# Rotary attention: the causal mask added by VectorE in the row-maximum instruction instead of by a TensorE product

## The edit

The mask product goes. A tile `later` of 128 x 512 in SBUF holds zeros in its first 384 columns and the mask in its last 128. VectorE adds the last `keys` columns of it to the score tile, negates the sum, writes it back over the scores in PSUM, and takes the minimum of the row in the same instruction. The casts of mask and identity to bf16 go, and one memset comes. The second attention, which has no mask, stays as it was.

```diff
-            def cast_masks():
-                dve.wait_ge(masks_loaded, 16)
-                nc.vector.tensor_copy(maskb[:], maskf[:])
-                nc.vector.tensor_copy(identb[:], ident[:]).then_inc(masks_ready, 1)
+            def clear_mask():
+                nc.vector.memset(later[:, 0:(T - 1) * P], 0.0).then_inc(mask_cleared, 1)

             def largest(b, g, j, t):
                 n = (g * GH + j) * T + t
                 dve.wait_ge(s_ready, b * 64 + n + 1)
                 keys = P * (t + 1) if causal else S
+                if causal:
+
+                    if b == n == 0:
+                        dve.wait_ge(masks_loaded, 16)
+                        dve.wait_ge(mask_cleared, 1)
+                    scores = bank("s", b, n)[:, 0:keys]
+                    nc.vector.tensor_tensor_reduce(scores, scores, later[:, T * P - keys:], -1.0, HIGHEST, ALU.add, ALU.min,
+                                                   nm[:, g, j * T + t:j * T + t + 1]).then_inc(s_used, 1)
+                    return
                 nc.vector.tensor_reduce(nm[:, g, j * T + t:j * T + t + 1], bank("s", b, n)[:, 0:keys], AXX, ALU.max,
                                         negate=True).then_inc(s_used, 1)
...
             def score(b, g, j, t):
                 n = (g * GH + j) * T + t
-                if causal and b == n == 0:
-                    pe.wait_ge(masks_ready, 1)
...
-                last = nc.tensor.matmul(out[:, 0:keys], qst[0:KS, g, j, t * P:(t + 1) * P], kst[0:KS, g, j, 0:keys],
-                                        start=True, stop=not causal)
-                if causal:
-                    last = nc.tensor.matmul(out[:, keys - P:keys], identb[:], maskb[:], start=False, stop=True)
-                last.then_inc(s_ready, 1)
+                nc.tensor.matmul(out[:, 0:keys], qst[0:KS, g, j, t * P:(t + 1) * P], kst[0:KS, g, j, 0:keys],
+                                 start=True, stop=True).then_inc(s_ready, 1)
```

More of the change, by code:

```diff
@@ L731, in _ @@
                     behind.offsets(1)
-                    behind.cast_masks()
+                    behind.clear_mask()
             def spread2(g):
@@ L940 @@
 PoolSteps = namedtuple("PoolSteps", "inverse_root turn halves_of halves_of_context set_half clear_stacks guard_of_ones")
-VectorSteps = namedtuple("VectorSteps", "moments offsets rotate keep_values largest cut_guard cast_masks")
+HIGHEST = 3.0e38
+VectorSteps = namedtuple("VectorSteps", "moments offsets rotate keep_values largest cut_guard clear_mask")
 ScalarSteps = namedtuple("ScalarSteps", "normalise keep_turned keep_rotated keep_projected keep_context keep_values")
@@ L1027, in attention_layer @@
             rounded, cutb = sb("rounded", [P, GH * T], BF16), sb("cutb", [P, 32], BF16)
-            maskf, maskb, identb = sb("maskf", [P, P]), sb("maskb", [P, P], BF16), sb("identb", [P, P], BF16)
+            later = sb("later", [P, T * P])
         wq, wk, wv = held.wq, held.wk, held.wv
@@ L1047, in attention_layer @@
         loaded, out_loaded, k_clear, half_ready = sem("loaded"), sem("out_loaded"), sem("k_clear"), sem("half_ready")
-        q_clear, init, masks_loaded, masks_ready, masked = sem("q_clear"), sem("init"), sem("masks_loaded"), sem("masks_ready"), sem("masked")
+        q_clear, init, masks_loaded, mask_cleared, masked = sem("q_clear"), sem("init"), sem("masks_loaded"), sem("mask_cleared"), sem("masked")
         stack = [sem(f"stack_loaded{g}") for g in range(NG)]
@@ L1151, in load_inputs @@
                 if causal:
-                    sp.dma_start(maskf[:], consts["causal"]).then_inc(masks_loaded, 16)
+                    sp.dma_start(later[:, (T - 1) * P:], consts["causal"]).then_inc(masks_loaded, 16)
             def fill_stacks():
@@ L1313, in cut_guard @@
                     nc.vector.transpose(cutT[:].bitcast(F32), cut[:].rearrange("p h n -> p (h n)").bitcast(F32)).then_inc(mT_ready, 1)
-            return VectorSteps(moments, offsets, rotate, keep_values, largest, cut_guard, cast_masks)
+            return VectorSteps(moments, offsets, rotate, keep_values, largest, cut_guard, clear_mask)
         def on_scalar(act):
@@ L1660, in _ @@
             ch.start(0)
-            moments, offsets, rotate, keep_values, largest, cut_guard, cast_masks = on_vector(dve, ch)
+            moments, offsets, rotate, keep_values, largest, cut_guard, clear_mask = on_vector(dve, ch)
             def heads(a, hf):
```

## The program it belongs to

```python
scores = jnp.einsum('bqhd,bkhd->bhqk', q, k) * scale
causal = jnp.tril(jnp.ones((S, S), dtype=bool))
scores = jnp.where(causal[None, None], scores, -jnp.inf)
attn = jax.nn.softmax(scores, axis=-1)
ctx = jnp.einsum('bhqk,bkhd->bqhd', attn, v).reshape(B, S, E)
```

## The kernel as it stood

| what | before |
|---|---|
| median of 3 runs | 1730.06 us |
| profiled execution, its span | 1735.91 us, 1734.2 us |
| PE busy, whole span | 1486.5 us (86%) |
| DVE busy, whole span | 1226.5 us (71%) |
| row maxima `rope_nm` (L1274) | 496 x 481 ns = 222.8 us + 16 in the lead |
| mask products (L1443) | 496 x 224 ns = 110.7 us |

### Its profile

The page is one execution under the profiler, slowest core; times in us unless marked ns, Lnnn a source line. Parts: engine busy times, 40 slices in busy tenths (PEclk is TensorE's granted clock), DMA queues, the critical chain, the costliest instruction groups (busy, mean ns, idle before and its releaser), DMA issues. The chain is left out here.

```text
span 1734.2 us, 27058 instructions
## 1 busy us (share of the span) xinstructions
PE 1486.5 (86%) x8781; PEld 867.2 (50%) x8787; DVE 1226.5 (71%) x3338; ACT 1044.9 (60%) x1817; POOL 816.4 (47%) x935
## 2 busy tenths in 40 slices
PE   3888888659999999677849999999999769999993
PEld 1445455424444444243324555555555347888872
DVE  1656667567888888357767887887798247677667
ACT  2454455526666666424635677777768666887874
POOL 2235533745666664325662022212204455788866
PEclk8889989859999999879957999999999869999996
DMA  6800000222222221000054544344433014444413
GB/s 214 296 6 1 1 1 1 56 66 76 75 76 72 75 76 39 1 17 1 9 117 117 138 125 125 84 131 124 122 90 82 26 52 122 138 144 147 129 40 129
DMA packets 98220, 144.79 MB, mean 83 GB/s; under 512 B 32514, under 2 KB 65411, under 8 KB 95504
## 3 DMA queue, kind: packets, MB, share of 16 engines
q1 hardware_dynamic: 93088, 134.59, 27.2%
q0 software_dynamic: 4992, 8.48, 1.4%
HBM read 104.92 MB, written 57.22 MB: 93 GB/s over the span
## 5 line engine op out<-in xcount | busy, mean ns | idle before, releaser
L1274 DVE TENSOR_REDUCE ctx_nm<-ctx_s 128x1 f32<-128x512 f32 x496 | 327.2, 683 | 70.3 <-PE ctx_s L1440 68.4
L1274 DVE TENSOR_REDUCE rope_nm<-rope_s 128x1 f32<-128x128 f32 x496 | 222.8, 481 | 60.2 <-PE rope_s L1443 58.5
L1849 ACT ACTIVATE rope_probs<-rope_st 128x1024 f32<-128x1024 f32 (+1 forms) x256 | 171.2, 702 | 126.7 <-PE rope_st L1999 125.4
L1849 ACT ACTIVATE ctx_probs<-ctx_st 128x1024 f32<-128x1024 f32 x192 | 190.2, 1022 | 63.1 <-PE ctx_st L1999 59.5
L1440 PE MATMUL ctx_s<-att_kst,att_qst 96*128 96x512 f32 x496 | 213.1, 456 | 15.2 <-PEq L120 7.7
L1440 PE MATMUL rope_s<-att_kst,att_qst 96*128 96x128 bf16 x496 | 146.0, 310 | 26.9 <-DMA att_kst<-rope_halves 13.8
L1999 PE MATMUL ctx_st<-att_qst,att_kst 98*128 98x512 f32 x512 | 166.2, 408 | 0.8 <-ACT ctx_probs L1849 0.7
L1440 PEld LDWEIGHTS ctx_s<-att_kst,att_qst 96*128 96x128 f32 x496 | 96.0, 194 | 131.1 <-issue 58.4
L1583 POOL TENSOR_SCALAR_AFFINE_SELECT rope_probs<-rope_probs 128x256 f32<-128x256 f32 x256 | 98.1, 409 | 103.2 <-ACT rope_probs L1849 103.0
L2015 PE MATMUL ctx_out<-ctx_probs,att_vaug 128*32 128x512 f32 x768 | 137.7, 619 | 0.6 <-ACT mo_we L1856 0.6
L3326 DVE TENSOR_TENSOR sw_hf<-sw_silu,sw_u 128x512 f32<-128x512 f32 x93 | 63.9, 687 | 75.8 <-ACT sw_silu L3078 69.3
(11 more groups left out here) (495 smaller groups left out, 3591.0 us busy)
## 6 DMA issues: line engine op xcount, KB each, us to landing
sw_raw<-in_L_ffn_all SPq DMA_DIRECT2D x25, 768.0 KB
sw_xs<-in_pad SPq DMA_DIRECT2D x65, 260.0 KB, 9.3
ctx_halves<-att_qk SPq DMA_DIRECT2D x24, 512.0 KB, 5.9
att_qst<-ctx_contexts SPq DMA_DIRECT2D x32, 384.0 KB
att_kst<-ctx_contexts SPq DMA_DIRECT2D x32, 384.0 KB
rope_halves<-att_qk SPq DMA_DIRECT2D x32, 256.0 KB, 3.2
att_qst<-rope_halves SPq DMA_DIRECT2D x32, 192.0 KB, 3.0
att_kst<-rope_halves SPq DMA_DIRECT2D x32, 192.0 KB, 3.2
```

The source lines that it names most:

```text
L1274: nc.vector.tensor_reduce(nm[:, g, j * T + t:j * T + t + 1], bank("s", b, n)[:, 0:keys], AXX, ALU.max, negate=True).then_inc(s_used, 1)
L1849: nc.scalar.activation(prob(n // GH % 2, n % GH)[:, u * units[0]:u * units[0] + units[u]], st_bank[u][:, 0:units[u]], ACT.Exp, scale=SCALE ...
```

## A guess before measuring

VectorE was to become the rotary attention's limit at 0.685 us a score, about 0.71 with waits, against 0.675: 496 x 0.03, some 15 us slower. Likeliest 1,744 us, range 1,704 to 1,764.

## On the chip

Run time stayed within half a per cent, down by 0.48%.

The kernel became slightly faster: 1722.3 us (median of 15 runs, 1717.83 to 1727.14) against 1728.2 us (15 runs); ratio 0.9952, interval [0.9932, 0.9971]. That is 0.48%, or 8.3 us of 1728.2; the medians differ by 5.9 us. The prediction said 1,744 us.

What follows compares the result with a forecast made beforehand.

Steps and rivals of the forecast that it cites:

- TensorE sets the pace, and VectorE has 0.1 us a score in hand.: Rotary attention, about 365 to 700 us: TensorE, 93% busy, limits at 0.675 us a score; VectorE, 85% busy, needs 0.573.
- A mask product costs 0.06 us, 30 us in all, if VectorE follows.: Rotary attention on TensorE: dropping one mask product per score saves 0.06 us, 496 times, about 30 us, if VectorE can follow.
- The row result leaves by an instruction of its own.: VectorE in the rotary attention: the row result was assumed to need a separate instruction per score, priced at 0.09 us.
- It costs 0.09 us, and VectorE 0.11 us a score in all, so VectorE becomes the limit.: VectorE, rotary attention: 0.02 for elements plus 0.09 for the result lifts 0.573 to 0.685 us a score, above today's 0.675.
- The way to the other side, 1,701 us.: Rotary attention: result leaves within the instruction, VectorE 0.595 us a score, TensorE limits at 0.615, kernel 1,701 us; faster 0.32.

## Looking back

### Why the prediction was wrong

**The main cause.** The mask products cost the kernel far less than their spacing on TensorE says, and VectorE's fused instruction costs almost nothing; a small gain is left. Four comparisons give the price of the 512 products, by the ratios to the kernel before and each give or take 3 to 6 us: 5.4 us with the plain reduction (leaving the products out alone: 1723.7 us), 12 us beside the fused instruction (products kept and zeros added: 1.0023, against 0.9952 for the change), 9.7 us with the plain reduction and the load of the stacked keys issued ahead of the guard rows' trip through DRAM (0.9969 against 0.9913), 11.6 us with the keys early and VectorE's instruction cut to the last 128 columns of each tile (0.9921 against 0.9854). Making each product twice cost 6.9 us: TensorE was busy 23.1 us longer in the stage, but its waits took up over half of that (for the keys' load they fell from 13.8 to 2.9 us). The fused instruction's price is from -0.17% (the change, 0.9952, against leaving the products out with the plain reduction, 0.9969) to +0.23% (about 4 us, the fused instruction with the products kept), with +0.12% between them when the keys come early. The measured -8.3 us is what these two leave.

**"TensorE sets the pace, and VectorE has 0.1 us a score in hand."** Only half right. VectorE had room for what was added, but TensorE did not stand alone. Its weight loads for the scores waited 63.6 us for VectorE to free a bank even before the change (84.5 after). Cutting VectorE's instruction to the last 128 columns took 5.7 us off the changed kernel and the earlier load of the keys about 5 us, each within the noise, but both together took 17 us (0.9952 to 0.9854), clear of it. With the keys early, TensorE's wait for them fell from 15.8 to 0.6 us, and waits for the exponentials, GpSimd's masking and the guard rows grew to 8.2, 8.0 and 3.9 us. So several limits of similar length stand side by side in this stage; the runs do not say how many.

**"A mask product costs 0.06 us, 30 us in all, if VectorE follows."** This step failed: the products were worth 5 to 12 us. The spacing is right where TensorE is dense, but it did not add up over the stage. The freed time turned into waits: those in front of TensorE's matmuls rose from 31.6 to 45.4 us (for VectorE to free a score bank from 5.3 to 11.2, for the keys' load from 13.8 to 15.8, the rest in small ones). And it turned into time at the lower clock: by the granted clock 25.2 us of the stage at 1.2 GHz became 40.7, worth at most 7.7 us. Of 30 us that leaves 8.5; the two profiled stages differ by 3.3, and the last 5 us are not accounted for by a row. All of this is one execution of each kernel.

**"The row result leaves by an instruction of its own."** Right: there are 512 reads of 138 ns. The Trainium skill, "VectorE: DVE Perf Modes", section "Two Vector instructions with no wait between them", has an operation with accumulator output as two instructions, and the trace agrees, 512 reads for 512 fused instructions.

**"It costs 0.09 us, and VectorE 0.11 us a score in all, so VectorE becomes the limit."** The step that set the wrong sign. In the trace of the kernel after, the instruction behind a read starts at the read's own start (520.18 and 520.70 us), so the read is mostly hidden. From 440 to 680 us VectorE was busy 201.3 us before and 215.7 after; over stages of 334.3 and 331.0 us with 496 scores that is 0.565 and 0.600 us a score, an increase of 0.034 and not 0.11. The main instructions are longer by 25 ns on average, which leaves some 0.01 us for the read, an estimate, and not 0.09. At 0.60 against the 0.675 of the old pace VectorE is no limit by its sum. I had taken the time of independent small operations (four in 0.37 us) for that of a read that follows its own main instruction. A slip in the sum beside it changes nothing: from 0.675 to 0.71 us a score is 0.035, or 17 us, where 0.03 and 15 us were written.

**The way to the other side, 1,701 us.** It had VectorE's price nearly right (0.02 us a score against 0.034) and still missed, since it took TensorE's 30 us whole: with the products left out and VectorE's old reduction kept the kernel took 1723.7 us.

### What to carry to other kernels

Where two engines of a stage are both above 80% busy, as here (93% and 85%), and also wait for loads, a saving on the busier one need not be its instructions' spacing times their number: the engine may only reach the next wait sooner. Before counting such a saving, add the same work once more and see what it costs: here a second mask product for every score cost 6.9 us, and the first was worth 5 to 12, while the spacing said 30. Price a short instruction that always follows a long one by the start of what comes behind it, not by its length or by the spacing of other short ones.

### What the runs showed of the hardware

Kernels without the mask products mostly spend more of the stage at the lower clock, which fits a TensorE that reaches its waits sooner: by the sum over 4 us stretches of the length times twice what the granted clock lacks of 1.00, 40.7, 46.3, 51.5, 39.1, 32.6 and 29.1 us without them, and 25.2, 29.5, 19.1, 25.0 and 26.6 us with them (19.1 with two products a score). In one place of the kernel after the granted clock fell after TensorE had waited 2.06 us for a load: it was 1.00 up to 633 us and 0.50 from 634 to 636, the 1.2 GHz level. A group of eight value products took 1.94 us there (at 633.62 us) where it took 1.06 us at 2.4 GHz (at 623.43 us). The Trainium skill, "TensorE: Matmul & The Clock Gate", section "Part 1: The HAM clock gate (the "warmup" mystery)", has the clock follow how busy TensorE was of late, between two levels; the trace agrees, with stretches at 1.00 and 0.50.

The copies between float32 and bf16 that VectorE does in the guard steps, on the row maxima's way to DRAM, are uneven: one took 1.28 us where the median of its kind is 0.17, while GpSimd ran an addition of 1.26 us that began 0.01 us earlier (503.00 and 503.01 us in the kernel after). No run here isolated that.
